# Scales of a 4-bit weight: loaded straight into all partitions instead of spread by TensorE

## The diff under test

For all 16 steps the scales now come by DMA into all partitions, in five pieces; the upper half of the partitions is loaded from ScalarE's queue and the lower from SyncE's. The splitting, the spreading matmuls, their copies and three filling matmuls ahead of the table are gone. The ids, the fourth group of centroids and the second part of the constants are loaded from GpSimd's queue. ScalarE makes the low match of step 0 as well, `Bx` takes its chunks at other steps, and the copies of `Bx` and `M` stand at another place in ScalarE's order. Half of chunk 6's result comes behind the last projection, and the last half chunk is added and stored in two units.

```diff
@@ -33,6 +33,9 @@
 HALF = 2 * TG
 
 
+UNITS = [(i // 2, i % 2 * HALF, HALF) for i in range(2 * CH - 1)] + [(CH - 1, HALF, TG), (CH - 1, HALF + TG, TG)]
+
...
@@ -41,10 +44,10 @@
 REDUCED = (0, 1, 14, 15)
 LOW, HIGH = 0, CPG - 1
 
-LOW_ON_ACT = [s for s in range(1, STEPS)]
+LOW_ON_ACT = [s for s in range(STEPS)]
 HIGH_ON_ACT = [s for s in range(STEPS // 2, STEPS)]
 
-BX_AT = {1: (0,), 2: (1,), 3: (2,), 4: (3, 4), 5: (5, 6), 6: (7,)}
+BX_AT = {1: (0, 1), 2: (2,), 3: (3,), 4: (4,), 5: (5,), 6: (6, 7)}
 
 SLOTS_OF_MATCHES = 3
 CATCH_UP = 3
@@ -54,19 +57,18 @@
 SPLIT = (QTS - 1) * ST
 OH = OQ // 2
 
-SPREAD = 2 * ST
+SCALE_PIECES = [(0, 2), (2, 4), (4, 8), (8, 12), (12, STEPS)]
+
+LATE_SCALES_AT = {3: 3, 5: 4}
 
 Y_AT = {8: (0,), 9: (1,), 10: (2,), 11: (3,), 13: (4,), 14: (5,), 15: (6,)}
 
 
 WARM_UP = 16
-KEEP_WARM = 3
 
 
 XP = 3
 STACKED = QTS - 1
-
-SR = 2 * STEPS
 SLOTS = P // RANK
 SLOT_PARTS = [(kx, km) for kx in range(XP) for km in range(XP)][:SLOTS]
 
...
         match = sb("match", [P, SLOTS_OF_MATCHES, CPG, 2, 2, SUB * OQ], BF16)
         w_sb = sb("w_sb", [P, 2, SUB * OQ], F32)
-        scale_f32 = sb("scale_f32", [XP * SR, SUB * OQ], F32)
-        scale_left = sb("scale_left", [XP * SR, SUB * OQ], F32)
-        scale_mid = sb("scale_mid", [XP * SR, SUB * OQ], BF16)
-        scale_parts = sb("scale_parts", [XP * SR, SUB * OQ], BF16)
-        pick_row = sb("pick_row", [P, SPREAD, 2, P // 2], BF16)
-        scale_sb = sb("scale_sb", [P, 2, SUB * OQ], F32)
...
         an_sb = sb("an_sb", [P, D], F32)
         bn_sb = sb("bn_sb", [P, D], F32)
         asel = sb("asel", [P, CH, BR], F32)
...
                             .broadcast_to([KK, GROUPS, u1 - u0, WORDS])).then_inc(s_pk[piece], 16)
 
-        def load_centroids(queue, groups):
+        def load_centroids(queue, groups, done):
 
             place = lambda c: c // CPG * KK * CPG + c % CPG
             for g in groups:
                 low, high = place(2 * g), place(14 - 2 * g)
                 queue.dma_start(cent_sb[g:P:GROUPS, :].rearrange("p (h l) -> p h l", l=2),
-                                bass.AP(cent.tensor, low, [[CPG, KK], [high - low, 2], [1, 2]])).then_inc(s_cent, 16)
-
-        def load_scales(queue, parts):
-
-            for k in parts:
-                queue.dma_start(scale_f32[k * SR:(k + 1) * SR, :], scales.rearrange("q s n -> (q s) n")).then_inc(s_sc, 16)
-
-        def load_late_scales(queue, qt):
-            for q in range(2):
-                queue.dma_start(scale_late[q * P // 2:(q + 1) * P // 2, qt * ST - SPREAD:(qt + 1) * ST - SPREAD, :],
-                                scales[q, qt * ST:(qt + 1) * ST, :].partition_broadcast(P // 2)).then_inc(
-                                    s_late[qt - SPREAD // ST], 16)
+                                bass.AP(cent.tensor, low, [[CPG, KK], [high - low, 2], [1, 2]])).then_inc(done, 16)
+
+        def load_scales(queue, piece, q):
+
+            u0, u1 = SCALE_PIECES[piece]
+            queue.dma_start(scale_sb[q * P // 2:(q + 1) * P // 2, u0:u1, :],
+                            scales[q, u0:u1, :].partition_broadcast(P // 2)).then_inc(s_sc[piece], 16)
 
         @block.sync
         def _(sp):
             def load_x(c):
                 sp.dma_start(x_sb[:, c, :], xT[c * P:(c + 1) * P, :]).then_inc(s_x[c], 16)
 
-            load_centroids(sp, (0, 1))
+            load_centroids(sp, (0, 1), s_cent)
             sp.dma_start(an_sb[:, :], A).then_inc(s_a, 16)
...
             sp.dma_start(bn_sb[:, :], Bn).then_inc(s_b, 16)
-            load_scales(sp, (0, 1, 2))
+            load_scales(sp, 0, 0)
             load_words(sp, 1)
-            for c in range(4):
+            load_scales(sp, 1, 0)
+            for c in range(3):
+                load_x(c)
+            load_scales(sp, 2, 0)
+            for c in range(3, 5):
                 load_x(c)
             load_words(sp, 2)
-            for c in range(4, CH):
+            for c in range(5, CH):
                 load_x(c)
-            load_late_scales(sp, 2)
-            load_late_scales(sp, 3)
+            load_scales(sp, 3, 0)
+            load_scales(sp, 4, 0)
             y_out = outT.rearrange("(c q) t -> q c t", q=P)
-            for i in range(2 * CH):
-                c, n = i // 2, i % 2 * HALF
+            for i, (c, n, size) in enumerate(UNITS):
                 sp.wait_ge(s_res, i + 1)
-                sp.dma_start(y_out[:, c, n:n + HALF], x_sb[:, c, n:n + HALF]).then_inc(s_out, 16)
-            sp.wait_ge(s_out, 16 * 2 * CH)
+                sp.dma_start(y_out[:, c, n:n + size], x_sb[:, c, n:n + size]).then_inc(s_out, 16)
+            sp.wait_ge(s_out, 16 * len(UNITS))
 
         @block.scalar
         def _(act):
@@ -267,14 +259,6 @@
                                      code[:, par, half_of].rearrange("p n q u o -> p (n q u o)"), ACT.Relu,
                                      bias=plus, scale=times).then_inc(s_act_match, 1)
 
-            def copy_scales(step):
-                if step >= SPREAD:
-                    return
-                act.wait_ge(s_sps, step + 1)
...
-                nc.scalar.activation(scale_sb[:, step % 2, :], ps[:, Y_BANK + step % 2, :], ACT.Copy).then_inc(s_scp, 1)
-
             def copy_m(qt, first=0, last=OQ, steps=ST):
                 act.wait_ge(s_m, ST * qt + steps)
...
             act.dma_start(con[:, 0:C_ADAPTER], consts[:, 0:C_ADAPTER].rearrange("(g k) n -> k g n", g=GROUPS)).then_inc(s_con, 16)
-            load_centroids(act, (2, 3))
-            act.dma_start(ids_sb[:, :], ids.partition_broadcast(P)).then_inc(s_ids, 16)
-            act.dma_start(con[:, C_ADAPTER:NCONST], consts[:, C_ADAPTER:NCONST]).then_inc(s_sides, 16)
-            mid = slice(SR, 2 * SR)
-            act.wait_ge(s_sides, 16)
-            act.wait_ge(s_own, 1)
-            for q in range(2):
-                nc.scalar.activation(pick_row[:, :, q, :], con[:, C_RANK:C_RANK + SPREAD].unsqueeze(2)
-                                     .broadcast_to([P, SPREAD, P // 2]), ACT.Copy, scale=own[:, q:q + 1]).then_inc(s_pick, 1)
-            act.wait_ge(s_sc, 16 * XP)
-            nc.scalar.activation(scale_parts[:, :], scale_f32[:, :], ACT.Copy).then_inc(s_first, 1)
-            act.wait_ge(s_split, 1)
-            nc.scalar.activation(scale_mid[:, :], scale_left[:, :], ACT.Copy).then_inc(s_mid, 1)
-            act.wait_ge(s_mid, 1)
-            nc.scalar.activation(scale_parts[mid, :], scale_mid[mid, :], ACT.Copy).then_inc(s_parts, 1)
+            load_centroids(act, (2,), s_cent)
+            load_scales(act, 0, 1)
+            load_scales(act, 1, 1)
+            act.wait_ge(s_zeros, 1)
+            nc.scalar.activation(early[:, :], zeros[:, 0:1], ACT.Relu)
+            load_scales(act, 2, 1)
 
             act.wait_ge(s_ag, 1)
             nc.scalar.activation(asel[:, :, :].rearrange("p c n -> p (c n)"),
@@ -307,10 +282,18 @@
                                  scale=1.0 - REDUCED[HIGH]).then_inc(s_nvalue, 1)
             act.wait_ge(s_nvalue, 2)
             for step in range(STEPS):
-                if step:
-                    copy_scales(step - 1)
+                if step in LATE_SCALES_AT:
+                    load_scales(act, LATE_SCALES_AT[step], 1)
                 if on_act(step, HIGH):
                     compare(step, HIGH)
+                if step == max(BX_AT) + SLOTS_OF_MATCHES:
+                    act.wait_ge(s_own, 1)
+                    act.wait_ge(s_bx, 1)
+                    for b in range(BPG):
+                        nc.scalar.activation(bxs[:, b * SEQ:(b + 1) * SEQ], ps[:, BX_BANK, b * SEQ:(b + 1) * SEQ],
+                                             ACT.Copy, scale=own[:, b:b + 1]).then_inc(s_bxs, 1)
+                if step % ST == SLOTS_OF_MATCHES and step > ST:
+                    copy_m(step // ST - 1)
                 if on_act(step, LOW):
                     compare(step, LOW)
                 if step == 1:
@@ -318,20 +301,15 @@
                     nc.scalar.activation(bsel[:, :, :].rearrange("p c n -> p (c n)"),
                                          ps[:, Y_BANK + 2:Y_BANK + 4, :].rearrange("p b n -> p (b n)"),
                                          ACT.Copy).then_inc(s_bsel, 1)
-                if step == max(BX_AT) + 1:
-                    act.wait_ge(s_own, 1)
-                    act.wait_ge(s_bx, 1)
-                    for b in range(BPG):
-                        nc.scalar.activation(bxs[:, b * SEQ:(b + 1) * SEQ], ps[:, BX_BANK, b * SEQ:(b + 1) * SEQ],
-                                             ACT.Copy, scale=own[:, b:b + 1]).then_inc(s_bxs, 1)
-                if step % ST == 1 and step > ST:
-                    copy_m(step // ST - 1)
             copy_m(QTS - 1, 0, OH, ST // 2)
             copy_m(QTS - 1, OH, OQ)
 
         @block.gpsimd
         def _(pool):
             nc.gpsimd.memset(zeros[:, :], 0.0).then_inc(s_zeros, 1)
+            load_centroids(pool, (3,), s_cent_last)
+            pool.dma_start(ids_sb[:, :], ids.partition_broadcast(P)).then_inc(s_ids, 16)
```

(98 more changed lines are left out.)

## The program it belongs to

```python
def _dequant(weight_packed, centroids, scales):
    hi = (weight_packed >> 4).astype(jnp.int32)
    lo = (weight_packed & 15).astype(jnp.int32)
    O = weight_packed.shape[0]
    idx = jnp.stack([hi, lo], axis=-1).reshape(O, -1)
    w = centroids[idx]
    s = jnp.repeat(scales, BLOCK_SIZE, axis=1)
    return w * s
...
Bx = jnp.einsum('bni,bri->bnr', x, B[adapter_ids])          # rank 16, 8 adapters
h = jnp.einsum('bnr,bor->bno', Bx, A[adapter_ids])
out = x + jnp.einsum('bsk,ok->bso', h, _dequant(weight_packed, centroids, scales))
```

## Where the time went without the edit

| what | before |
|---|---|
| time, median of 3 runs (lowest to highest) | 92.95 us (92.54 to 93.2) |
| time of the profiled execution, and its span | 93.21 us, 91.4 us |
| TensorE, matmul busy | 78.2 us (86%) |
| VectorE busy | 76.2 us (83%) |
| ScalarE busy | 58.8 us (64%) |
| GpSimd busy | 4.6 us (5%) |
| mean granted TensorE clock | 0.962 |
| bytes moved by DMA | 22.52 MB, mean 246 GB/s |

### Its profile

The page is one execution under the profiler, slowest core; times in us unless marked ns, Lnnn a source line. Parts: engine busy times, 40 slices in busy tenths (PEclk is TensorE's granted clock), DMA queues, the critical chain, the costliest instruction groups (busy, mean ns, idle before and its releaser), DMA issues.

```text
span 91.4 us, 1905 instructions
## 1 busy us (share of the span) xinstructions
PE 78.2 (86%) x779; PEld 37.0 (41%) x779; DVE 76.2 (83%) x131; ACT 58.8 (64%) x48; POOL 4.6 (5%) x11
## 2 busy tenths in 40 slices
PE   5990699795999999999999499999999799998400
PEld 2330697123354444444444244342544355464100
DVE  0064999999999999999969699999999989595850
ACT  0000858279992995637079999999999999901000
POOL 1000139200000000000000000000000000000000
PEclk9999579999999999999999999999999999999975
DMA  0659999999999999999500002808392561947695
GB/s 7 86 224 345 246 428 419 419 423 416 423 423 409 427 427 258 197 229 226 122 4 0 0 11 113 346 0 335 124 396 70 210 249 72 380 183 290 276 402 240
DMA packets 5400, 22.52 MB, mean 246 GB/s; under 512 B 1072, under 2 KB 1328, under 8 KB 3984
## 3 DMA queue, kind: packets, MB, share of 16 engines
q1 hardware_dynamic: 4800, 22.22, 66.9%
q10 hardware_dynamic: 592, 0.18, 0.9%
HBM read 14.01 MB, written 8.39 MB: 245 GB/s over the span
## 4 chain that ended last, share of the span: by engine, by line
PE 57%; DVE 17%; ACT 11%; DMA 6%; issue 3%; ACTq 2%; DVEq 1%
PE ps L514 20%; PE ps L538 12%; PE ps L574 10%; ACT match L266 9%; PE ps L559 8%; DMA ids_sb<-ids 6%; DVE match L400 5%; PE ps L532 5%; DVE x_sb L429 4%; PE ps L551 2%; DVE code L379 2%; ACTq L216 1%; ACT scale_sb L276 1%; DVEq L110 1%; ACTq L284 1%
## 5 line engine op out<-in xcount | busy, mean ns | idle before, releaser
L514 PE MATMUL ps<-match,table 128*32 128x512 bf16 x512 | 31.5, 380 | 3.0 <-ACT match L266 2.3
L266 ACT ACTIVATE match<-code,value,nvalue 128x2048 bf16<-128x2048 uint16 x15 | 31.4, 2094 | 1.7 <-DVE code L379 1.7
L400 DVE TENSOR_SCALAR match<-code,value 128x2048 bf16<-128x2048 uint16 x41 | 30.7, 803 | 0.4
L514 PEld LDWEIGHTS ps<-match,table 128*32 128x32 f16 x512 | 12.6, 96 | 24.4 <-issue 6.4
L429 DVE TENSOR_TENSOR x_sb<-ps,x_sb 128x1024 f32<-128x1024 f32 x16 | 18.8, 1218 | 2.9 <-PE ps L574 2.8
L266 ACT ACTIVATE match<-code,ntop,value 128x2048 bf16<-128x2048 uint16 x8 | 16.8, 2096 | 0.0
L538 PE MATMUL ps<-w_sb,asel 128*128 128x256 f32 x48 | 13.6, 405 | 0.0
L574 PE MATMUL ps<-bxs,m_sb 32*128 32x512 f32 x64 | 10.3, 640 | 0.4 <-ACT m_sb L282 0.4
L538 PEld LDWEIGHTS ps<-w_sb,asel 128*128 128x128 f32 x48 | 8.1, 189 | 5.7 <-issue 4.7
L379 DVE TENSOR_SCALAR code<-words 128x1024 uint16<-128x1024 uint16 x24 | 8.6, 421 | 0.1
L559 PE MATMUL ps<-x_sb,bsel 128*32 128x512 f32 x64 | 8.1, 601 | 0.0
(11 more groups left out here) (51 smaller groups left out, 36.1 us busy)
## 6 DMA issues: line engine op xcount, KB each, us to landing
x_sb<-xT SPq DMA_DIRECT2D x8, 1024.0 KB, 18.1
outT<-x_sb SPq DMA_DIRECT2D x16, 512.0 KB, 2.8
scale_late<-scales SPq DMA_DIRECT2D x4, 512.0 KB, 29.4
words<-packed SPq DMA_DIRECT2D x1, 1024.0 KB, 18.1
words<-packed SPq DMA_DIRECT2D x1, 768.0 KB, 7.8
an_sb<-A SPq DMA_DIRECT2D x1, 512.0 KB, 3.9
bn_sb<-B SPq DMA_DIRECT2D x1, 512.0 KB, 7.2
words<-packed SPq DMA_DIRECT2D x1, 256.0 KB, 5.7
```

What stands on the lines that cost most here:

```text
L266: nc.scalar.activation(match[:, slot, j].rearrange("p n q o -> p (n q o)"), code[:, par, half_of].rearrange("p n q u o -> p (n q u o)"), A ...
L400: nc.vector.tensor_scalar(match[:, step % SLOTS_OF_MATCHES, j].rearrange("p n q o -> p (n q o)"), code[:, par, half_of].rearrange("p n q u ...
L514: last = nc.tensor.matmul(ps[t * KK:(t + 1) * KK, W_BANK[slot], :], table[:, j, k, :], columns, start=(j == ORDER[0] and k == 0), stop=(j ...
```

## Measured

The edit cost 15.3% of the run time.

| kernel | time, us | ratio to before (95% interval) |
|---|---|---|
| before | 92.91 (92.54 to 93.2) | 1 |
| changed | 108.11 (106.81 to 109.83) | 1.153 (1.145 to 1.162) |

Some executions of the changed kernel and of the experiments ran disturbed, at a lower granted clock; ratios and the times quoted from here on are of the undisturbed ones alone (106.8 us for the changed kernel in two of them; a third took 107.8 us and is in the ratio), while the profiled execution of the changed kernel was a disturbed one, of 109.36 us and a span of 107.6 us.

A forecast was written before the change was run, and what follows sets the result against it. The prediction took a start-up chain, not throughput, to bound the kernel where the change acts first, with VectorE full beside a full TensorE afterwards. Its terms summed to 4.2 us, giving 88.8 us, range 86.8 to 91.4.

The forecast's parts named there:

- 2 MB more on a full DMA: Scale loads ahead of the x chunks: if ids, words or x come 5 us late, TensorE starves; about 94.5 us.
- The start: Start-up chain: ids from GpSimd's queue 0.3 us; step 0's low match ending near 18.8 instead of 21.49, 2.7 us.
- The ids: Start: ids leave from GpSimd's queue, not third behind the ACT queue's other loads; up to 1.8 us, 0.3 credited.
- the one that it loses: Start: VectorE loses one match, 0.7 us of its row, included in the 2.7 us for the first matches.
- a term that was put at 0.2 us: Step 8: scale copies (0.60 us each) leave ScalarE, so its matches are not late; 0.2 us.
- The end: Last projection and store: chunk 6's additions start half a projection earlier, 0.3 us; half-size last store, 0.4 us.

## Afterwards

### Why the prediction was wrong

The forecast was 88.8 us and faster; the kernel takes 106.8 us undisturbed. The main cause is the form of the scale loads, 10.9 us of it (5.9 us for the second queue and 5.0 us for loads of 64 partitions instead of 128); the second is the place of the copies of `M`, 7.3 us once the loads are cured. With all scales loaded over 128 partitions on one queue and the copies put back the kernel took 88.6 us; half of its partitions hold the wrong scales, so this is the price of the two causes and not a finished kernel.

**The step that failed first: the scale loads were given no cost.** The prediction named 2 MB more on a full DMA only as the way in which the time could come out slower, and priced that at 94.5 us by a delay of 5 us. The last chunk of `x` came 16.5 us later (55.5 instead of 39.0 us; 54.9 us in the undisturbed profile of the changed kernel with the copies put back). The bytes do not explain that: with all scales loaded over 128 partitions on one queue, at the same place in the order, the kernel took 95.9 us, the DMA ran at 416 to 427 GB/s from 10 to 40 us, and the last chunk of `x` was there at 40.1 us. What costs is that each load reaches only 64 partitions. Such loads ran at 207 to 234 GB/s with the DMA engines fully busy, half of what the same engines gave `x` behind them (423 GB/s). The kernel before showed this already, 207 and 223 GB/s from 35 to 43 us, where it cost nothing: TensorE was busy all that time. The change puts 2 MB of such loads ahead of the last chunks of `x`, and the upper half of the rest among them, 3 MB in all. An estimate from the rate of 215 GB/s measured from 23 to 28 us with both halves on one queue: 3 MB take 14.6 us, most of the 16.5 us; with both halves on one queue only 2 MB are ahead, 9.8 us, and the last chunk came 10.4 us later (49.4 us).

The Trainium skill, SBUF — State Buffer, section "Door 1: The DMA port swizzle", says that partitions 0 to 63 reach 8 of the 16 ports by which DMA writes, and 64 to 127 the other 8, with about 218 GB/s as the limit for 8 ports. The measured rates agree with it in size; the 234 is of a window that still holds a little of `x`. That the ports are the reason is the page's; the runs show that the width makes the difference and exclude the bytes and the repeated source (read from distinct rows the kernel took 109.3 us).

**Two queues did not put the halves together.** The halves of one piece could in principle run at once. In the last two pieces they do not meet: ScalarE's queue issues its half when its order allows, at 24.86 and 32.29 us, and these upper halves overtake chunks of `x` that stand ahead of the lower halves on SyncE's queue. From 32 to 34 us the two queues (q1 is SyncE's, q10 ScalarE's; packets, MB, share of the DMA engines' time) moved as much each, and 266 GB/s together:

```profile
q1 hardware_dynamic: 33, 0.26, 51.5%
q10 hardware_dynamic: 33, 0.27, 47.6%
```

From 38 to 40 us SyncE's queue has no half-width load left ahead of its last chunk, and it is the same, 0.25 and 0.28 MB and 262 GB/s. So a half-width load on the second queue takes half of the engines' time from `x` on the first and holds both together near the half-width rate. At the start ScalarE's queue puts 1 MB beside the first loads: `A` took 6.6 us from issue to landing instead of 3.9 in the kernel before, the first words 10.2 instead of 5.7, `B` 11.7 instead of 7.2. With both halves on one queue these were 4.4, 4.6 and 5.7 us, and the kernel took 100.9 us, 5.9 us less. The same page of the Trainium skill, under "Can I just issue two DMAs to hit both halves?", answers no: two such loads at once were only 6% faster than one. This case agrees that two queues bring no full rate (266 GB/s), and it adds a loss, the 5.9 us.

**The start: forecast as 3.0 us earlier, it is 1.8 us later, and 6.1 us earlier where the loads are in time.** The ids were credited with 0.3 us. They came before VectorE asked for them, but in the changed kernel the second part of the constants (2.3 us of wait), the first words (2.6 us) and `B` (3.6 us) took their place, and the first projection began at 23.87 us instead of 22.08. With the full-width loads it began at 15.98 us, 6.1 us ahead of the kernel before. There VectorE went on behind the ids at 5.73 instead of 7.97 us, and its six first matches took 4.07 us where the kernel before had seven in 6.98 us; the one that it loses had been priced at 0.7 us, though the row that was read has four in 5.00 us. GpSimd, which had been busy 3.00 of 6 us from 10 to 16 us with splitting the scales and the table, has no work there; that this is why the matches are faster is not shown. So the term was too small, and its condition, that the loads keep up, did not hold in the changed kernel. The lead is not kept whole either: it is 3.1 us at the second projection (22.99 instead of 26.08 us), ahead of which TensorE waits 2.16 us for `x`, and 6.0 us again at the eighth (46.12 instead of 52.16 us). There the kernel before had waited 1.27 us for a match of ScalarE behind the scale copies, a term that was put at 0.2 us.

**A part of the change was overlooked.** The prediction speaks of the scale copies that leave ScalarE and not of the copy of `M` that moves. That copy must end before TensorE may start the next quarter's projections. Three matches later in ScalarE's order, and with full-width loads, it made TensorE wait 4.84 us and run the next matmuls at a granted clock of 0.50 to 0.60, 2.66, 2.07 and 2.09 us instead of 1.91, 1.13 and 1.14 (2.6 us). Put back alone, with full-width loads, it brought 7.3 us; put back alone in the changed kernel, 3.4 us; there the wait for the late `x` comes first and the waits for the copy are shorter, 1.6 and 2.4 us.

**The end: forecast as 0.7 us less, it is 1.6 us more.** The two chains at the end, from the projection of step 14 on; the kernel before:

```profile
81.03 1.09 PE ps L532 x8
82.12 1.07 PE ps L574 x8
83.19 1.10 PE ps L532 x8
...
84.64 1.15 PE ps L574 x8
...
85.82 1.22 DVE x_sb L429
```

and the changed kernel:

```profile
95.62 1.09 PE ps L497 x8
96.71 1.06 PE ps L527 x4
97.77 1.09 PE ps L497 x8
98.86 1.08 PE ps L527 x4
99.94 0.02 issue
99.97 1.23 DVE x_sb L395
```

From the first of these lines to the end of the span it is 10.4 us before and 12.0 us after (91.4 less 81.03, 107.6 less 95.62), and 11.9 us in the undisturbed profile of the kernel with full-width loads. Half of a chunk's result (x4) takes TensorE 1.06 us, as long as the whole (x8, 1.07 us). Its four products of 32 rows each lie on four row groups of the array and run side by side, so leaving out two of them saves nothing, and the second half costs 1.08 us again. The last projection does not start earlier (2.15 us behind the line of step 14, 2.16 before), and one more 1.08 us stands behind it. The Trainium skill, TensorEngine Tiling (Array Packing), section "Key Properties", says that different tiles of the array can load weights and multiply in parallel; the equal times of x4 and x8 agree, if the row groups are such tiles. The smaller last store did not help either: the last two, of 256 KB each, took 3.5 us (median) from issue to landing, the last four of 512 KB in the kernel before 2.7 us. Before the change VectorE's last addition ended 3.2 us before the end of the span, and now it ends 4.1 us before it. Of the 1.6 us, 0.9 us are thus behind the last addition and 0.7 us ahead of it: three half chunks and not two are left to add behind the last projection, in four additions without a gap (3.55 us instead of 2.36). Their stores queue up, and the DMA is full in the last windows of the changed kernel:

```profile
102.00:104.00 2.00, 0.00 (x0) 0.00 (x0) 1.52 (x3) 0.00 (x0) 0.00 (x0) 0.88 1.00 399
104.00:106.00 2.00, 0.00 (x0) 0.00 (x0) 0.00 (x0) 0.00 (x0) 0.00 (x0) 0.50 1.01 368
```

This reading rests on the traces alone: no run changed the end by itself.

**The sum.** That the kernel with both causes taken away takes 88.6 us, next to the 88.8 us forecast, is luck and does not save the terms: its first projection was 3.1 us earlier than forecast, and the end was some 2.3 us worse (1.6 more instead of 0.7 less).

### What to carry to other kernels

A DMA that is busy is not yet a DMA at its rate: read the GB/s beside the share for each kind of load, and price new loads by the rate that their own shape shows, here half for 64 partitions. For a copy that moves in one engine's order, ask which engine waits for it and what is full ahead of it. Before halving a group of matmuls for an earlier start, see whether its members run side by side, because then half of it takes as long as the whole.

### What was not expected of the hardware

- Loads of 64 partitions ran at 207 to 234 GB/s with the DMA share at 1.0, loads of 128 partitions at 416 to 427 GB/s, with 64 reads of the same source rows in both.
- A load of 64 partitions on a second queue took half of the DMA engines' time from `x` on the first (0.28 MB beside 0.25 MB from 38 to 40 us), and the two together moved 262 GB/s.
- Full-width loads of all 4 MB of scales (95.9 us) cost no more than loading 0.5 MB of them in two halves (96.7 us).
- A wait of 4.84 us on TensorE was followed by matmuls at a granted clock of 0.50 to 0.60 that took 2.6 us more, so the wait cost one and a half times its length.
